# Host layouts, load queues, norm statistics and the attention scores of a four-layer graph network

**Trace summary.** How to read it: one execution, slowest core, us unless ns; L and a number is a source line. 1 busy time by engine, 2 the same in 40 slices (tenths; PEclk the granted TensorE clock), 3 DMA queues, 4 the chain that set the end, 5 groups by cost and what they waited for, 6 DMA issues and landing times.

```text
span 123.8 us, 2650 instructions; the slowest of 8 cores (120.5 to 123.8 us)
## 1 busy us (share of the span) xinstructions
PE 114.5 (93%) x838; PEld 107.1 (87%) x838; DVE 91.9 (74%) x299; ACT 73.2 (59%) x197; POOL 51.2 (41%) x109
## 2 busy tenths in 40 slices
PE   7859999999999999999999999997986998989991
PEld 7758999999998998999999899985866998988990
DVE  0259877477889989589899889999997839976201
ACT  4144384488766797688677857658446036554430
POOL 5206994542224324210425523336683536242500
PEclk9995999999999999999999999999997569999999
DMA  3896000000000000000000000000000000101011
GB/s 73 185 290 222 5 5 0 0 3 0 0 8 0 3 0 0 5 0 0 0 8 0 0 0 0 5 0 0 0 0 5 5 0 9 33 0 48 0 42 42
DMA packets 3497, 3.09 MB, mean 25 GB/s; under 512 B 507, under 2 KB 3100, under 8 KB 3484
## 3 DMA queue, kind: packets, MB, share of 16 engines
q1 hardware_dynamic: 3484, 2.92, 8.7%
HBM read 2.40 MB, written 0.52 MB: 24 GB/s over the span
## 4 chain that ended last, share of the span: by engine, by line
PE 69%; issue 8%; DVE 7%; POOL 6%; DMA 4%; ACT 4%; SPq 0%; POOLq 0%; ACTq 0%; DVEq 0%
PE psum L744 14%; PE psum L757 9%; PE psum L762 7%; PE psum L763 7%; PE psum L751 6%; PE psum L767 6%; PE psum L737 6%; PE psum L905 6%; PE psum L777 4%; DMA adj_nat<-adj 4%; POOL rstd L345 2%; POOL y L360 2%; PE psum L949 2%; PE psum L842 1%; DVE state L491 1%
## 5 line engine op out<-in xcount | busy, mean ns | idle before, releaser
L367 POOL TENSOR_TENSOR state_lo<-state,state_hi 128x256 fp32r<-128x256 f32 x20 | 15.3, 766 | 30.4 <-ACT state_hi L649 30.3
L762 PE MATMUL psum<-m_hi,gate_hi 128*128 128x256 f32 x60 | 18.9, 318 | 0.7 <-ACT r_gate L662 0.6
L763 PE MATMUL psum<-m_hi,gate_lo 128*128 128x256 f32 x60 | 16.7, 280 | 0.0
L767 PE MATMUL psum<-m_lo,gate_hi 128*128 128x256 f32 x60 | 16.5, 287 | 0.0
L762 PEld LDWEIGHTS psum<-m_hi,gate_hi 128*128 128x128 f32 x60 | 11.3, 189 | 1.3 <-ACT r_gate L662 0.8
L905 PE MATMUL psum<-rh,gate_u 128*128 128x256 f32 x40 | 12.2, 387 | 0.0
L345 POOL TENSOR_TENSOR rstd<-var_eps,minus_half 128x2 f32<-128x2 f32 x16 | 11.5, 718 | 0.5
L657 ACT ACTIVATE m_hi<-psum 128x256 fp32r<-128x256 f32 x20 | 7.5, 382 | 6.9 <-PE psum L751 6.8
L763 PEld LDWEIGHTS psum<-m_hi,gate_lo 128*128 128x128 f32 x60 | 11.3, 189 | 0.1
L666 ACT ACTIVATE z_gate<-psum,gate_b 128x256 f32<-128x256 f32 x20 | 9.4, 472 | 3.0 <-PE psum L767 2.9
L473 DVE SCALAR_TENSOR_TENSOR rh<-r_gate,state 128x256 f32<-128x256 f32 x20 | 9.2, 461 | 2.6 <-ACT r_gate L662 2.5
(11 more groups left out here) (154 smaller groups left out, 345.1 us busy)
## 6 DMA issues: line engine op xcount, KB each, us to landing
x<-x SPq DMA_DIRECT2D x4, 128.0 KB, 6.3
gate_raw<-gates SPq DMA_DIRECT2D x1, 512.0 KB, 7.1
out<-x SPq DMA_DIRECT2D x4, 128.0 KB, 1.8
weight_raw<-weight SPq DMA_DIRECT2D x1, 448.0 KB, 5.8
theta_raw<-theta SPq DMA_DIRECT2D x1, 320.0 KB, 6.3
adj_nat<-adj SPq DMA_DIRECT2D x1, 256.0 KB, 4.6
adj_tr<-adj_t SPq DMA_DIRECT2D x1, 256.0 KB, 4.8
bias_rows<-bias SPq DMA_DIRECT2D x1, 33.0 KB
```

The source lines that it names most:

```text
L367: pool.tensor_tensor(state_lo[g], state[g], state_hi[g].bitcast(F32), ALU.subtract).then_inc(state_lo_set, 1)
L762: pe.matmul(out, gate_hi[:, which, :], v_hi, start=start, stop=False, skip_group_check=True)
L763: return pe.matmul(out, gate_lo[:, which, :], v_hi, start=False, stop=False, skip_group_check=True)
L767: return pe.matmul(out, gate_hi[:, which, :], v_lo, start=False, stop=False, skip_group_check=True)
```

**Timings so far.**

| | before |
|---|---|
| time, median of 3 | 124.45 us (124.07 to 124.97) |
| span of the profiled execution, slowest core | 123.8 us (cores: 120.5 to 123.8) |
| TensorE matmul / weight load busy | 114.5 us (93%) / 107.1 us (87%) |
| VectorE / ScalarE / GpSimd busy | 91.9 / 73.2 / 51.2 us |
| chain that ended last | TensorE 69%, issue 8%, VectorE 7%, GpSimd 6%, DMA 4%, ScalarE 4% |
| DMA | 3484 packets on q1, 3.09 MB in all |

**Task.**

```python
# x (32, 256, 128), adj (256, 256)
# L0: Chebyshev hops, both adjacencies the same
xs = [X, X A, 2 X A A - X, X A, 2 X A A - X]; out = relu(concat(xs) @ Theta1 + bias)
# L1: 5 steps of a gated unit
m_in = m_out = adj @ h;  av = concat(m_in, m_out);  u3 = h @ u3_w.T + u3_b
z = sigmoid(av @ w3_w.T + w3_b + u3);  r = sigmoid(av @ w4_w.T + w4_b + u3)
hv = tanh(av @ w5_w.T + w5_b + (r * h) @ u5_w.T + u5_b);  h = (1 - z) * h + z * hv
# L2: attention
e = (x @ a_i)[:, :, None] + (x @ a_j)[:, None, :]
mean, var of e over both node axes
e = (e - mean) * rsqrt(var + 1e-14) * adj + adj
e = where(e >= 0, e, 0.2 * e);  alpha = softmax(e, axis=1)
h = sigmoid(alpha @ x)
# L3: x, A x, A^2 x, A^3 x (twice, same adjacency) times weight_1
```

**Change tried.** Four parts, and a new order of all four lists of turns (with PSUM banks given anew).

Loads: x, the adjacency, its transpose and the output have, in HBM, the layout of the tiles, so each partition's row is one piece. SyncE's queue begins with the adjacency; x of graph 0 and the transposed adjacency go out from ScalarE's queue. The row tiles of the bias product are padded to 128 partitions (memset by GpSimd), and 8 wake-up products run where 11 did.

Norms: one `bn_stats` reads both node tiles interleaved, so that its even and odd halves are the two tiles; there is no `bn_aggr`.

Attention: ScalarE makes h2 from x2 directly, in natural rows, with scale and bias from GpSimd. VectorE makes the scores as products with accumulation against the attention vectors, copied to all partitions by the host. The products write into `kept` and `lifted`. TensorE's turn, column and variance products are gone; it spreads both scores as rows, and one 512-wide `bn_stats` on the bank gives means and variances. The leaky step, the maximum and the bias take both node tiles in one instruction each.

```diff
-                sp.dma_start(x0[0].rearrange("p (t f) -> p t f", t=NT), x_dram[0]).then_inc(x_landed[0], 16)
-                sp.dma_start(adj_nat[:], adj.rearrange("(t p) w -> p t w", p=P)).then_inc(adj_landed, 16)
-                sp.dma_start(adj_tr[:], adj_t.rearrange("(t p) w -> p t w", p=P)).then_inc(adj_t_landed, 16)
...
+                sp.dma_start(adj_nat.rearrange("p t n -> p (t n)"), adj).then_inc(adj_landed, 16)
+                sp.dma_start(x0[1], x[:, 1]).then_inc(x_landed[1], 16)
+                sp.dma_start(theta_raw[:], theta).then_inc(theta_landed, 16)
+                sp.wait_ge(bias_zero, 1)
+                sp.dma_start(bias_rows[0:LOW + 1, :], bias0).then_inc(bias_landed, 16)
...
+                act.dma_start(x0[0], x[:, 0]).then_inc(x_landed[0], 16)
+                act.dma_start(adj_tr.rearrange("p t n -> p (t n)"), adj_t).then_inc(adj_t_landed, 16)
...
-                        for t in range(NT):
-                            last = dve.bn_stats(tiles(stats[layer][g], t, 6), tiles(source[g], t))
-                        last.then_inc(stats_set[layer], 1)
...
-                            last = dve.bn_aggr(tiles(mean_var[layer][g], t, 2), tiles(stats[layer][g], t, 6))
+                        dve.bn_stats(moments_of[layer][g], source[g].rearrange("p (t f) -> p f t", t=NT)).then_inc(stats_set[layer], 1)
...
+                        pool.tensor_tensor(out[g], minus_mean[layer][g], rstd[layer][g], ALU.mult).then_inc(done, 1)
...
-                    act.activation(h2[g], bank("turn2", g)[:, 0:N], ACT.Relu, accum_out=node_sum[g]).then_inc(h2_set, 1)
+                    for t in range(NT):
+                        last = act.activation(tiles(h2[g], t), tiles(x2[g], t), ACT.Relu, bias=shrink2[g][:, t:t + 1], scale=rstd[2][g][:, t:t + 1])
...
+                        for side in range(2):
+                            product = (kept if side == 0 else lifted)[g][:, t * P:(t + 1) * P]
+                            last = dve.scalar_tensor_tensor(product, tiles(h2[g], t), 1.0, att_rows[:, side, :], ALU.mult, ALU.mult,
+                                                            accum_out=spread[g][:, 2 * t + side:2 * t + side + 1])
...
+                    dve.bn_stats(moments[g], bank("row", g).rearrange("p (s n) -> p n s", s=2)).then_inc(moments_set, 1)
...
+                        for side in range(2):
+                            last = pe.transpose(out[:, side * N + t * P:side * N + (t + 1) * P],
+                                                spread[g][:, 2 * t + side:2 * t + side + 1].to_broadcast([P, P]), ident[:])
...
+                    dve.scalar_tensor_tensor(scores[g], scores[g], LEAK, scores[g], ALU.mult, ALU.max).then_inc(leaky_set, 1)
...
+                    dve.tensor_reduce(top[g], scores[g].rearrange("p (t n) -> p t n", t=NT), AX.X, ALU.max).then_inc(top_set, 1)
```

The order around the attention of graph 0, in VectorE's list:

```diff
-    kept:2.3 m_lo:3.2 spread:0 square:0 lift:2.3 ht_lo:1.4 state:2.3 rh:3.2 variance:0 m_lo:1.4 ht_lo:2.4 shift:0
-    kept:3.2 lift:3.2 scores_t0:0 rh:1.4 state:3.2 m_lo:2.4 kept:1.4 leaky_t0:0 scores_t1:0 lift:1.4 ht_lo:3.3
+    x2:0 m_lo:2.3 stats2:0 ht_lo:3.2 kept:1.3 lift:1.3 state:1.3 rh:2.3 m_lo:3.2 spread_t1:0 spread_t0:0 kept:2.3
+    lift:2.3 rh:3.2 state:2.3 ht_lo:1.4 moments:0 kept:3.2 half_variance:0 second:0 variance:0 lift:3.2 ht_lo:2.4
+    state:3.2 m_lo:1.4 shift:0 scores_t0:0 scores_t1:0 m_lo:2.4 rh:1.4 ht_lo:3.3 leaky:0 kept:1.4 top:0 lift:1.4
```

More of the change, by code:

```diff
@@ L38 @@
 LEAK = 0.2
-WAKES = 11
+WAKES = 8
 LOW = 32
@@ L61 @@
[L61 to L65, removed]
@@ new lines @@
+    state:2.0 kept:0.1 m_lo:1.1 lift:0.1 ht_lo:2.1 state:0.1 rh:1.1 m_lo:2.1 ht_lo:0.2 kept:1.1 lift:1.1 state:1.1
+    m_lo:0.2 m_lo:3.0 rh:0.2 kept:0.2 rh:2.1 lift:0.2 state:0.2 kept:2.1 ht_lo:1.2 lift:2.1 rh:3.0 ht_lo:0.3
+    state:2.1 m_lo:1.2 kept:3.0 m_lo:0.3 ht_lo:2.2 rh:1.2 lift:3.0 state:3.0 rh:0.3 kept:1.2 m_lo:2.2 kept:0.3
+    lift:0.3 ht_lo:3.1 state:0.3 rh:2.2 lift:1.2 ht_lo:0.4 state:1.2 m_lo:3.1 m_lo:0.4 kept:2.2 lift:2.2 rh:3.1
+    ht_lo:1.3 rh:0.4 state:2.2 kept:0.4 lift:0.4 ht_lo:2.3 kept:3.1 m_lo:1.3 lift:3.1 state:0.4 state:3.1 rh:1.3
@@ new lines @@
+    stats3:0 variance:1 ht_lo:3.4 x2:2 second:1 stats2:2 shift:1 scores_t0:1 m_lo:3.4 scores_t1:1 leaky:1 rh:3.4
+    spread_t0:2 spread_t1:2 kept:3.4 top:1 moments:2 nbias:1 half_variance:2 lift:3.4 second:2 state:3.4 inv_t0:1
+    variance:2 values_t0:1 inv_t1:1 x2:3 values_t1:1 shift:2 stats2:3 h3_lo:0 scores_t0:2 scores_t1:2 x3:1 leaky:2
+    stats3:1 spread_t0:3 spread_t1:3 top:2 nbias:2 moments:3 half_variance:3 second:3 variance:3 result:0 inv_t1:2
+    h3_lo:1 values_t1:2 inv_t0:2 shift:3 values_t0:2 scores_t0:3 scores_t1:3 leaky:3 top:3 x3:2 nbias:3 stats3:2
@@ new lines @@
+    hops0_b:3 h0_turned:3 m_hi:0.0 h1_hi:1 state0:1 state_hi:1.0 m_hi:1.0 r_gate:0.0 h1_hi:2 hops0_a:3 z_gate:0.0
+    cand:0.0 m_hi:2.0 r_gate:1.0 state0:2 state_hi:0.1 state_hi:2.0 ht_hi:0.1 z_gate:1.0 cand:1.0 m_hi:0.1
+    r_gate:2.0 state_hi:1.1 h1_hi:3 ht_hi:1.1 z_gate:2.0 r_gate:0.1 cand:2.0 z_gate:0.1 m_hi:1.1 state_hi:2.1
+    cand:0.1 ht_hi:2.1 r_gate:1.1 state_hi:0.2 m_hi:2.1 ht_hi:0.2 z_gate:1.1 cand:1.1 state0:3 state_hi:3.0 m_hi:0.2
+    state_hi:1.2 m_hi:3.0 r_gate:0.2 z_gate:0.2 r_gate:2.1 cand:0.2 z_gate:2.1 ht_hi:1.2 state_hi:0.3 cand:2.1
@@ new lines @@
+    r_gate:3.0 ht_hi:0.3 m_hi:1.2 z_gate:3.0 state_hi:2.2 m_hi:0.3 ht_hi:2.2 r_gate:1.2 cand:3.0 r_gate:0.3
+    z_gate:1.2 state_hi:3.1 m_hi:2.2 z_gate:0.3 cand:0.3 ht_hi:3.1 r_gate:2.2 state_hi:0.4 cand:1.2 ht_hi:0.4
+    cand:2.2 state_hi:1.3 m_hi:3.1 m_hi:0.4 z_gate:2.2 r_gate:3.1 ht_hi:1.3 r_gate:0.4 state_hi:2.3 z_gate:0.4
+    cand:0.4 ht_hi:2.3 z_gate:3.1 m_hi:1.3 cand:3.1 r_gate:1.3 state_hi:3.2 m_hi:2.3 ht_hi:3.2 z_gate:1.3 cand:1.3
+    r_gate:2.3 m_hi:3.2 h2:0 state_hi:1.4 z_gate:2.3 cand:2.3 r_gate:3.2 ht_hi:1.4 z_gate:3.2 state_hi:2.4 cand:3.2
@@ new lines @@
+    ht_hi:2.4 m_hi:1.4 state_hi:3.3 m_hi:2.4 r_gate:1.4 ht_hi:3.3 z_gate:1.4 cand:1.4 r_gate:2.4 m_hi:3.3
+    weights_t1:0 power2_hi weights_t0:0 z_gate:2.4 r_gate:3.3 cand:2.4 z_gate:3.3 h2:1 cand:3.3 tanh:0 state_hi:3.4
+    ht_hi:3.4 m_hi:3.4 r_gate:3.4 h2:2 z_gate:3.4 cand:3.4 h3_hi:0 h3_turned:0 weights_t0:1 weights_t1:1 tanh:1 h2:3
+    hop_a:0 hop_b:0 hop_c:0 weights_t1:2 h3_hi:1 weights_t0:2 h3_turned:1 hop_c:1 tanh:2 hop_a:1 hop_b:1
+    weights_t0:3 weights_t1:3 h3_hi:2 tanh:3 h3_turned:2 hop_b:2 hop_a:2 hop_c:2 h3_hi:3 h3_turned:3 hop_a:3 hop_c:3
@@ L86 @@
+    hop_b:3
 """
 TENSOR = """
[L88 to L92, removed]
@@ L98 @@
[L98 to L102, removed]
@@ L103 @@
[L103 to L107, removed]
@@ L108 @@
-    hop3_c:0@5 attend_t1:1 hop3_a_low:0 hop3_b:0@4 out3_a:0 turn2:3@6 out3_b:0 out3_c:0 column:3@0 row:3@5 var:3@1
-    attend_t0:2@3 turn3:1@7 attend_t1:2 hop3_a:1@4 hop3_b:1@6 out3:1@2 hop3_c:1@0 hop3_a_low:1 out3_b:1 out3_a:1
-    attend_t0:3@1 out3_c:1 attend_t1:3 turn3:2@7 hop3_a:2@3 hop3_b:2@5 hop3_c:2@6 hop3_a_low:2 out3:2@4 out3_b:2
-    out3_a:2 out3_c:2 turn3:3@0 hop3_a:3@2 hop3_b:3@1 out3:3@7 hop3_a_low:3 hop3_c:3@5 out3_b:3 out3_a:3 out3_c:3
+    wake@0 power0@7 hop0_a:0@6 power0_rest hop0_a_low:0 power1@5 turn0:1@6 turn0:0@4 hop0_a:1@3 hop0_b:0@7 out0:0@4
@@ new lines @@
+    turn0:2@5 out0:1@7 out0_hops:0 out0:2@5 hop0_a:2@6 hop0_a_low:2 hop0_a_low:1 hop0_b:1@4 hop0_b:2@6 out0_hops:1
+    turn1:0@6 hop0_b:3@4 turn0:3@6 adj:0.0@7 adj_low:0.0 out0_hops:2 out0:3@6 u3:0.0@7 w4:0.0 turn1:1@5 adj:1.0@4
+    adj_low:1.0 w4_low:0.0 w5:0.0@5 hop0_a:3@3 hop0_a_low:3 w34:0.0 adj:2.0@4 u5:0.0 adj_low:2.0 u3:1.0@7 w4:1.0
+    w4_low:1.0 w5:1.0@5 turn1:2@3 out0_hops:3 turn:0.1@3 w34:1.0 u5:1.0 adj:0.1@6 adj_low:0.1 u3:2.0@3 w4:2.0
+    w4_low:2.0 u3:0.1@5 w4:0.1 turn:1.1@7 w34:2.0 w4_low:0.1 w5:2.0@6 u5:2.0 adj:1.1@3 w34:0.1 adj_low:1.1 w5:0.1@6
@@ new lines @@
+    u5:0.1 turn:2.1@5 u3:1.1@7 w5:1.1@3 w4:1.1 w4_low:1.1 adj:2.1@6 adj_low:2.1 turn:0.2@5 w34:1.1 u5:1.1 adj:0.2@4
+    turn1:3@5 u3:0.2@7 adj_low:0.2 w5:2.1@3 adj:3.0@5 adj_low:3.0 w4:0.2 w4_low:0.2 u3:2.1@4 u3:3.0@6 w4:2.1 w34:0.2
+    w4_low:2.1 w5:0.2@5 u5:0.2 w5:3.0@7 w34:2.1 turn:1.2@5 w4:3.0 w4_low:3.0 u5:2.1 u3:1.2@4 turn:0.3@2 adj:1.2@5
+    adj_low:1.2 w34:3.0 adj:0.3@3 adj_low:0.3 turn:2.2@2 w4:1.2 w4_low:1.2 u5:3.0 u3:0.3@5 w4:0.3 adj:2.2@2
+    w4_low:0.3 w34:1.2 adj_low:2.2 w5:0.3@7 w34:0.3 u5:0.3 turn:3.1@4 u3:2.2@3 w4:2.2 w4_low:2.2 w5:1.2@7 u5:1.2
@@ new lines @@
+    w5:2.2@4 turn:0.4@2 u5:2.2 adj:3.1@7 adj:0.4@5 u3:0.4@2 adj_low:3.1 adj_low:0.4 w34:2.2 u3:3.1@4 w4:3.1
+    w4_low:3.1 w4:0.4 turn:1.3@5 w4_low:0.4 u3:1.3@3 w5:0.4@7 adj:1.3@6 adj_low:1.3 w34:0.4 u5:0.4 turn:2.3@5
+    w34:3.1 w5:3.1@2 u5:3.1 u3:2.3@7 w4:1.3 adj:2.3@5 w4_low:1.3 w5:1.3@6 adj_low:2.3 back:0@2 turn:3.2@4 w34:1.3
+    u5:1.3 adj:3.2@2 w4:2.3 w4_low:2.3 adj_low:3.2 u3:3.2@6 w5:2.3@4 w34:2.3 u5:2.3 w4:3.2 w4_low:3.2 turn:1.4@2
+    w5:3.2@7 row:0@4 w34:3.2 u3:1.4@3 u5:3.2 turn:2.4@2 adj:1.4@6 adj_low:1.4 adj:2.4@7 u3:2.4@5 adj_low:2.4 w4:1.4
@@ new lines @@
```

(113 more changed lines are left out.)

154 lines of the change are left out of this document (52 added, 102 removed).

**Effect.** Change in run time: +2.4%.

The change made the kernel slower: 127.89 us (127.16 to 128.62) against 124.64 us of the kernel before beside it, a ratio of 1.0237 (95% interval 1.0187 to 1.0287). Runs that the whole chip disturbed are left out of all ratios, but can stand in the median and range of a run, so a ratio need not be the quotient of the two medians beside it. In the profiled execution the slowest core has a span of 125.8 us, where it was 123.8.

The account below looks back on a forecast made before the run. TensorE was taken to bound the kernel from about 14 to 82 us, not at either end. 124.45 - 1.2 - 0.7 - 1.7 + 0.8 = 121.65, perhaps another 0.5 off: 121.1 us, range 118.3 to 123.7 (8 of 10 cases).

Parts of the forecast that it names:

- The chain of the attention gets shorter, and 1.2 us of TensorE's idle time come back, with 0.5 us of later gaps: Attention of four graphs, 80 to 100 us: two engine crossings fewer; of 2.6 us TensorE idle, 1.2 back, plus 0.5 later.
- The first product starts 1.2 us sooner: Kernel start: adjacency no longer waits behind x and rows are longer pieces, so the first product starts 1.2 us sooner.
- VectorE's added work costs 0.8 us: Attention: VectorE works roughly 0.5 us more a graph; exposed for half of it in three graphs, costing 0.8 us.
- Less work on TensorE gives 0.7 us: TensorE's full stretch, graph 0: transposes, column products and variance product leave, two transposes come; about 0.7 us won.
- VectorE's savings in the norms win nothing under TensorE's full stretch: Earlier norms: each saves VectorE about 470 ns, but this falls under TensorE's full stretch and wins nothing.
- The new order may give 0.5 us: Whole kernel: the re-fitted order, together with output stored in longer rows, may give another 0.5 us.
- No change of the clock: Granted clock, which fell to 0.71 in the second stretch of 80 to 100 us: no change counted.
- The strongest way to the other side: Attention stage: VectorE becomes the limit, its 2 us extra all exposed, clock low for longer; ends near 125.8 us.

**Why the prediction was wrong.**

The main cause of the 2.4% is a chain that got in the way of other graphs' work. After the change the attention scores need h2, the relu of the normalised x2, in natural rows. ScalarE makes it as soon as GpSimd has worked off x2_half, variance, mean, rstd and shrink one by one, and VectorE makes the scores of it. Both engines work off their queues in order and hold the gates of the graphs still in the recurrent layer behind it: in one case of graph 1, a candidate of graph 3 whose product was done at 86.98 us began at 88.15 us, behind h2. In the changed kernel VectorE stood still for 2.8 us and ScalarE for 2.6 us on this, 2.1 and 1.0 us of it with recurrent work behind. The last state update of the recurrent layer came 4.4 us later (98.1 us, was 93.7, medians of the eight cores), while the stretch from there to the end became 1.7 us shorter. So it is not that the attention's own tail got longer.

With h2 made from x2 without waiting for GpSimd and without scale and bias, all else as changed, the kernel took 124.1 us, a ratio of 0.994 to the kernel before, where the change stands at 1.024, and the last state update came at 95.2 us. The same shortcut in the kernel before gave only 0.4% (ratio 0.996, interval 0.991 to 1.000). So these 3.7 us are the latency that the change exposed and, in a part that was not separated, a 0.18 us shorter activation (8 of them, 1.5 us of ScalarE). The waits of VectorE and ScalarE are no measure of the loss: with the new operations in the old order neither waited for this chain, TensorE waited 2.9 us for the products, and the kernel took 128.9 us.

Step by step:

- **The chain of the attention gets shorter, and 1.2 us of TensorE's idle time come back, with 0.5 us of later gaps.** This is the step that failed. Counting crossings between engines was the error: from x2 of graph 1 to shift, its last small score step, 8.45 us passed before (81.18 to 89.63) and 9.01 us after (83.94 to 92.95), each on the slowest core. The two normalisations of 486 ns on GpSimd went, but two activations of 486 ns on ScalarE (where one of 380 ns with its sum stood) and four products on VectorE came, into the queues that feed the recurrent layer. Before, the chain ran through GpSimd, TensorE and ScalarE and reached VectorE only behind them, as a 156 ns copy with no wait ahead of it. TensorE's idle time from 80 to 110 us rose from 3.3 to 5.9 us.
- **The first product starts 1.2 us sooner.** Wrong in sign. The adjacency came sooner, as forecast (its conversion starts at 4.9 us, was 5.4, medians of the eight cores), but the first product also needs the transposed adjacency, second on ScalarE's queue, and that came later: 7.5 us, was 6.7. On the slowest core it was 8.05 us, not 6.60, and the first product began at 8.82, not 7.37 us. With the start of the change alone the kernel before took 125.87 against 124.97 us, a ratio of 1.0085. In the changed kernel, putting the loads back in one queue brought the first product back to 7.5 us and gave no difference in time that can be told (127.6 us, ratio 1.0243), so the start is at most a minor part.
- **VectorE's added work costs 0.8 us.** Right as far as can be told. A product took 286 to 355 ns where 300 was estimated, the wide statistic 689 where 600 was. With all products left out the kernel took 126.65 us, 0.8 points or about 1 us less than with them. The intervals overlap, and part of that is the shorter chain.
- **Less work on TensorE gives 0.7 us.** Busy time fell from 114.5 to 110.7 us, but part of that is that no stretch at the lower clock fell into 90 to 100 us, and three fewer wake-up products. Whatever was won is covered by the waits.
- **VectorE's savings in the norms win nothing under TensorE's full stretch.** Right: with the norms alone changed the ratio is 1.0013 (0.996 to 1.0066), though VectorE's busy time fell by 3.5 us. That is 0.22 us for each of 16 norms, where 0.47 was reckoned. The reckoning added up mean durations, but the instructions overlap: 32 of 278 ns kept VectorE busy for 7.5 us, not 8.9.
- **The new order may give 0.5 us.** It may have given more: the new operations in the old order with the old loads took 128.9 us, against 127.6 us in the new order with one queue. Layouts and granted clock differed too.
- **No change of the clock.** Missed, but not the cause of the loss. From 92 to 102 us the granted clock of five of eight cores averaged under 1.0 before (0.66 to 0.83), and only one after, at 0.98. From 8 to 16 us the lowest core had 0.79 before and 0.57 after, when TensorE had idled 4.3 us ahead of its first product (1.7 us before). But three cores of the changed kernel kept 1.00 there after idling 3.6 to 4.6 us. Over the whole span the mean over the cores was 0.982 before and 0.985 after.
- **The strongest way to the other side**, a slower kernel because VectorE becomes the limit of the attention stage and the clock stays low for longer, named the right stage but not the way. Leaving the work out gave about 1 us, and taking away the wait for GpSimd gave 3.7; the clock fell less there than before.

**What to carry to other kernels.**

When a step moves to another engine, look at what stands behind it in that engine's queue, not only at how many engines the chain crosses. Here waits of about 1 us at a time in the queues that feed the bottleneck cost more than the old chain through engines whose waits nobody felt. Measure the exposure by removing the dependency (take an input that is ready earlier) and do the same to the old kernel as a control. Then look at where the time was lost: the time of one fixed instruction, such as the last state update, tells whether a stage or its tail became longer. Moving the waiting turn later in a fixed order can just move the wait, as it did here (129.47 us); whether moving every later step of the chain with it would help was not tried.

**What the runs showed that was not expected.**

- Splitting the first loads over two queues made one of them late, and longer pieces in fewer packets (1916 and 288 on two queues, where 3484 were on one) did not make up for it. With row-wise layouts on one queue the conversion of the transposed adjacency began at 6.7 us (median of the eight cores), as in the kernel before (6.7); with two queues in the changed kernel it began at 7.5 us. The Trainium skill (DMA: Bandwidth & Descriptors, Queues, rings and completion order) says that each DMA engine takes turns between the queues that have work, a packet at a time; that agrees with an early load of one queue being slowed by what the other has already been given. The spread is wide: with the start alone changed the median was 6.8 us and the latest core 8.2.
- The interleaved `bn_stats` over 256 elements took 428 ns, where two of 128 took 278 ns each and two `bn_aggr` 159 ns each.
- A relu from SBUF with scale and bias per partition took 486 ns for 128 columns, and 302 ns without them. It was not GpSimd at work beside it: in the pair that begins at 87.36 us GpSimd had nothing to do. Scale and bias were not tried apart.
- A granted clock below full speed differs from core to core within one execution. From 92 to 102 us the kernel before had it on five cores of eight. The changed one kept the full clock on seven and was slower still (on core 0, 124.2 us against 122.3).
